# A selective-scan layer whose drives and whose input convolution are made on TensorE from diagonal matrices

### Which function is being tuned?

```python
xz = hidden_states @ in_proj_w
x, z = jnp.split(xz, 2, axis=-1)
xpad = jnp.pad(x, ((0, 0), (D_CONV - 1, 0), (0, 0)))
acc = jnp.zeros_like(x)
for k in range(D_CONV):
    acc = acc + conv_w[:, k] * xpad[:, k:k + seqlen, :]
x = jax.nn.silu(acc + conv_b)
dt_low, Bm, Cm = jnp.split(x @ x_proj_w, [DT_RANK, DT_RANK + D_STATE], axis=-1)
dt = jax.nn.softplus(dt_low @ dt_proj_w + dt_bias)
...
def step(h, inp):
    u_t, dt_t, B_t, C_t = inp
    dA = jnp.exp(dt_t[:, :, None] * A)
    dBu = dt_t[:, :, None] * B_t[:, None, :] * u_t[:, :, None]
    h = dA * h + dBu
    y_t = jnp.einsum('bdn,bn->bd', h, C_t)
    return (h, y_t)
...
y = jnp.swapaxes(y, 0, 1) + D_param * x
y = y * jax.nn.silu(z)
return y @ out_proj_w
```

### What was edited?

In the input stage GpSimd makes 16 diagonal matrices of the taps, TensorE convolves by four products into one PSUM bank (with the moving tile shifted by one token for each tap), and ScalarE's silu reads that bank and adds the bias. TensorE also turns B to tokens by channels for each chunk; the bf16 parts are gone.

In the scan every drive is a product: for each of 8 blocks of 128 tokens, transposed du (stationary) times a diagonal matrix with B of one state on its diagonal (moving). The diagonals are made once for a batch and state, by ScalarE or VectorE. ScalarE writes the decay into a ring of five buffers, VectorE scans in place, GpSimd multiplies by C in place, and TensorE sums from there. The skip term D*x becomes a first product into the sum. Seven of the diagonals lie where x of the residual was kept, so x is loaded in pairs of row tiles and loaded again at the end.

```diff
+            def convolve(q, m):
+                h = q % HB
+                bank_free("k", q, m)
+                pe.wait_ge(x_copied, MT * q + m + 1)
+                for tap in range(NTAP):
+                    mm = pe.matmul(PS[:, bank_of("k", q, m), :], tap_diag[:, m, tap, :],
+                                   xpad[:, m, h * CH + tap:h * CH + tap + CH], start=tap == 0, stop=tap == NTAP - 1)
+                mm.then_inc(conv_psum, 1)
+
...
+            def turn_b(c):
+                pe.wait_ge(xd_copied, c + 1)
+                bank_free("b", c, 0)
+                for i in range(TC):
+                    mm = pe.transpose(PS[:, bank_of("b", c, 0), i * NBC:(i + 1) * NBC], xd[0:NBC, c % 2, i * P:(i + 1) * P],
+                                      ident[0:NBC, 0:NBC])
+                mm.then_inc(bT_psum, 1)
+
...
-                act.activation(xc[:, q % XS, m, :], conv[:, m, :], ACT.Silu).then_inc(silu_x, 1)
+                act.activation(xc[:, q % XS, m, :], PS[:, bank_of("k", q, m), :], ACT.Silu,
+                               bias=cbias[:, m:m + 1]).then_inc(silu_x, 1)
...
+                    op = act.activation(early.diag[:, state, t, :], ident[:, :], ACT.Copy, scale=early.bT[:, t, state:state + 1])
...
-            def convolve(q, m):
-                h = q % HB
-                acc = PS[:, CBANK, :]
-                for tap in range(NTAP):
-                    src = xpad[:, m, h * CH + tap:h * CH + tap + CH]
-                    if tap == 0:
-                        dve.wait_ge(x_copied, MT * q + m + 1)
-                        if q or m:
-                            dve.wait_ge(conv_step, NTAP * (MT * q + m))
-                        dve.tensor_scalar(acc, src, taps[:, m, 0:1], cbias[:, m:m + 1],
-                                          ALU.mult, ALU.add).then_inc(conv_step, 1)
-                    else:
-                        dve.wait_ge(conv_step, NTAP * (MT * q + m) + tap)
-                        if tap == NTAP - 1 and q:
-                            dve.wait_ge(silu_x, MT * (q - 1) + m + 1)
-                        dve.scalar_tensor_tensor(out=conv[:, m, :] if tap == NTAP - 1 else acc, in0=src,
-                                                 scalar=taps[:, m, tap:tap + 1], in1=acc, op0=ALU.mult,
-                                                 op1=ALU.add).then_inc(conv_step, 1)
-
...
+            taps_loads.wait(pool)
+            for m in range(MT):
+                for tap in range(NTAP):
+                    pool.tensor_scalar(tap_diag[:, m, tap, :], ident[:, :], taps[:, m, tap:tap + 1], None, ALU.mult
+                                       ).then_inc(taps_made, 1)
...
+RING = 5
+DIAG_DVE_FIRST = (3, 5, 7, 9, 11, 13, 15)
+DIAG_DVE = (2, 5, 8, 11, 14)
+IN_X = 7
...
+        def diag(s):
+
+            if s < EARLY_DIAGS:
+                return early.diag[:, s, :, :]
+            if s < EARLY_DIAGS + IN_X:
+                k = 4 * (s - EARLY_DIAGS)
+                return X[:, k:k + 4, :].rearrange("p a (i x) -> p (a i) x", x=P)
+            return diag_own[:, s - EARLY_DIAGS - IN_X, :, :]
+
+        def row_pair(j):
+
+            k = 4 * IN_X + 2 * (j % 2)
+            return X[:, k:k + 2, :]
 
...
+            def drive(u):
+
+                b, m, s = u // (MT * NST), u // NST % MT, u % NST
                 G = b * MT + m
+                if u >= 2:
+                    pe.wait_ge(scanned, u - 1)
+                if s == 0:
+                    pe.wait_ge(duT_made, HALVES * (G + 1))
+                if m == 0:
+                    if s in plan.by_act[b]:
+                        pe.wait_ge(diag_act, plan.act_count(b, s))
+                    else:
+                        pe.wait_ge(diag_dve, plan.dve_count(b, s))
+                for t in range(TPB):
+                    half, i = divmod(t, TPB // HALVES)
+                    mm = pe.matmul(PS[:, drives(s) + half, i * P:(i + 1) * P], duT[G % 2][:, t, :], diag(s)[:, t, :],
+                                   start=True, stop=True)
+                mm.then_inc(driven, 1)
+
+            def turn_du(G, half):
+
                 if half == 0:
-                    pe.wait_ge(dt_in[m % 2], 32 * (2 * b + m // 2 + 1))
-                if m == 0 and half == 0:
-                    pe.wait_ge(bT_made, b + 1)
-                else:
-                    pe.wait_ge(duT_made, HALVES * G + half)
+                    pe.wait_ge(du_in, 16 * (G + 1))
+                pe.wait_ge(duT_made, HALVES * G + half)
                 for i in range(TPB // HALVES):
                     t = half * TPB // HALVES + i
-                    mm = pe.transpose(PS[:, TB, i * P:(i + 1) * P], du[m % 2][:, t * P:(t + 1) * P], ident[:, :])
+                    mm = pe.transpose(PS[:, TB, i * P:(i + 1) * P], du[:, t * P:(t + 1) * P], ident[:, :])
                 mm.then_inc(duT_psum, 1)
 
...
-            def turn_scaled(b, m, s, u):
-                pe.wait_ge(scanned, u - 1)
-                for half in range(HALVES):
-                    pe.wait_ge(scaled_made, HALVES * (NA * (b * MT + m) + by_act(s)) + half + 1)
-                    for i in range(TPB // HALVES):
-                        mm = pe.transpose(PS[:, (s % 2) * HALVES + half, i * P:(i + 1) * P],
-                                          scaled[:, half * TPB // HALVES + i, :], ident[:, :])
-                    mm.then_inc(act_bu, 1)
-
-            def broadcast_b(b, m, s, u, first_two):
-                if by_pool(s) is not None:
-                    return
-                if by_act(s) is not None:
-                    turn_scaled(b, m, s, u)
-                    return
-                if not first_two:
-                    pe.wait_ge(scanned, u - 1)
...
+            def skip_term(G):
+
+                if G == 0:
+                    pe.wait_ge(d_made, MT)
+                else:
+                    pe.wait_ge(yz_done, G)
+                pe.wait_ge(xc_in, 16 * (G + 1))
                 for i in range(HALVES):
-                    mm = pe.matmul(PS[:, (s % 2) * HALVES + i, :], pick[:, BY_DVE.index(s), :],
-                                   bc_parts[:, bass.ds(b * SEQ + i * BANK, BANK)], start=True, stop=True)
-                mm.then_inc(b_psum, 1)
-
-            def sum_states(b, m, s):
-                u = unit(b, m, s)
-                if s == 0 and not (isinstance(b, int) and b == 0 and m == 0):
-                    pe.wait_ge(y_read, b * MT + m)
-                pe.wait_ge(hC_done, u + 1)
+                    mm = pe.matmul(PS[:, YB + i, :], d_diag[:, G % MT, :], xc[:, i * BANK:(i + 1) * BANK],
+                                   start=True, stop=False, skip_group_check=True)
+                mm.then_inc(xc_used, 1)
+
+            def sum_states(u):
+                s = u % NST
+                if s == 0:
+                    skip_term(u // NST)
+                pe.wait_ge(weighed, u + 1)
                 for i in range(HALVES):
-                    mm = pe.matmul(PS[:, YB + i, :], ident[:, :], hC[:, u % NHC, i * BANK:(i + 1) * BANK],
-                                   start=s == 0, stop=s == NST - 1, skip_group_check=True)
+                    mm = pe.matmul(PS[:, YB + i, :], ident[:, :], ring[:, u % RING, i * BANK:(i + 1) * BANK],
+                                   start=False, stop=s == NST - 1, skip_group_check=True)
                 mm.then_inc(summed, 1)
 
...
+            drive(0)
+            for u, b, m, s in units():
+                if u + 1 < UNITS:
+                    drive(u + 1)
+                if u >= LAG:
+                    sum_states(u - LAG)
+                if s in (TURN, TURN + 1) and u // NST + 1 < BATCH * MT:
+                    turn_du(u // NST + 1, s - TURN)
...
+            def decay(u):
+                G, s = divmod(u, NST)
+                if u >= RING:
+                    act.wait_ge(summed, u - RING + 1)
+                if s == 0:
+                    act.wait_ge(dt_in[G % 2], 16 * (G // 2 + 1))
+                act.activation(ring[:, u % RING, :], dt[G % 2][:, :], ACT.Exp, scale=a_neg[:, G % MT, s:s + 1]).then_inc(decayed, 1)
+
...
+            def make_diag(b, s, t):
+
+                if t == 0 and b:
+                    act.wait_ge(driven, (MT * b - 1) * NST + s + 1)
+                op = act.activation(diag(s)[:, t, :], ident[:, :], ACT.Copy, scale=bT[:, b * TPB + t, s:s + 1])
+                if t == TPB - 1:
+                    op.then_inc(diag_act, 1)
+
+            decay(0)
+            decay(1)
+            for t in range(TPB):
+                make_diag(0, 2, t)
...
-                dve.tensor_tensor(pair_of(s), du[m % 2][:, :], pair_of(s), ALU.mult).then_inc(dve_bu, 1)
-
...
+            def scan(u):
+                dve.wait_ge(decayed, u + 1)
+                dve.wait_ge(driven, u + 1)
+                drive = PS[:, drives(u % NST):drives(u % NST) + HALVES, :].rearrange("p a n -> p (a n)")
+                own = ring[:, u % RING, :]
+                dve.tensor_tensor_scan(own, own, drive, 0.0, ALU.mult, ALU.add).then_inc(scanned, 1)
+
```

(194 more changed lines are left out.)

439 lines of the change are left out of this document (155 added, 284 removed).

### What does the profiler show before the change?

One profiled execution on the slowest core, in us unless ns is written; L12 is line 12 of the kernel. 1 busy time (PEld: TensorE's weight loads), 2 busy tenths in 40 slices (PEclk: granted clock), 3 DMA queues, 4 the chain that ended last, 5 costly groups with the idle time before them and its releaser, 6 DMA issues. The chain is left out here.

```text
span 2519.8 us, 34697 instructions
## 1 busy us (share of the span) xinstructions
PE 2231.9 (89%) x11166; PEld 1307.0 (52%) x11167; DVE 1775.4 (70%) x2696; ACT 1327.1 (53%) x2550; POOL 1379.7 (55%) x1040
## 2 busy tenths in 40 slices
PE   8894888988988989499995699999998569999998
PEld 3342444544544545399993434434444336666666
DVE  7998999999999999655556888989895751111100
ACT  5777887787787786322223536666665211111110
POOL 1545999899899896277765413333333123334332
PEclk9997999999999999699997879999999779999999
DMA  5457346025025022644447623333321603333322
GB/s 167 151 188 252 101 141 200 17 84 200 18 84 201 17 67 68 212 72 71 72 62 161 132 54 80 74 78 69 78 53 57 202 27 83 69 70 71 74 51 26
DMA packets 160819, 248.95 MB, mean 99 GB/s; under 512 B 33233, under 2 KB 105745, under 8 KB 160530
## 3 DMA queue, kind: packets, MB, share of 16 engines
q1 hardware_dynamic: 131394, 208.02, 27.0%
q0 software_dynamic: 29280, 39.11, 9.5%
HBM read 161.08 MB, written 90.57 MB: 100 GB/s over the span
## 5 line engine op out<-in xcount | busy, mean ns | idle before, releaser
L1266 POOL TENSOR_TENSOR scan_hC<-scan_h,scan_c_all 128x1024 f32<-128x1024 f32 x256 | 612.4, 2416 | 65.6 <-DVE scan_h L1121 64.6
L1121 DVE TENSOR_TENSOR_SCAN scan_h<-scan_dA,banks 128x1024 f32<-128x1024 f32 x224 | 504.6, 2275 | 21.9 <-ACT scan_dA L1043 13.3
L896 PE MATMUL banks<-scan_hC,all_ident 128*128 128x512 f32 x1024 | 486.5, 599 | 26.4 <-DVE scan_xc L1128 26.4
L2397 ACT ACTIVATE attn_pt<-banks 128x1024 f32<-128x1024 f32 (+3 forms) x384 | 290.9, 811 | 169.3 <-PE banks L2345 167.4
L1036 ACT ACTIVATE scan_scaled<-mamba_duT,mamba_bT 128x128 f32<-128x128 f32 x1024 | 311.9, 387 | 21.9 <-PE banks L873 21.5
L2288 POOL TENSOR_SCALAR_AFFINE_SELECT attn_pt<-attn_pt 128x256 f32<-128x256 f32 x256 | 102.6, 407 | 330.0 <-ACT attn_pt L2397 326.5
L896 PEld LDWEIGHTS banks<-scan_hC,all_ident 128*128 128x128 f32 x1024 | 185.1, 191 | 179.4 <-issue 129.2
L3133 DVE TENSOR_TENSOR ffn_y<-banks,ffn_gates 128x512 f32<-128x512 f32 x31 | 21.5, 692 | 328.5 <-PE banks L2872 321.7
L3184 POOL DMA_INDIRECT out<-ffn_y,ffn_ids x64 | 105.3, 1645 | 268.5 <-DVE ffn_y L3133 257.3
L2419 DVE TENSOR_REDUCE attn_m_lo<-banks 128x1 f32<-128x512 f32 (+3 forms) x368 | 225.2, 655 | 27.8 <-PE banks L2310 21.9
L2310 PE MATMUL banks<-attn_K,attn_Q 96*128 96x512 bf16 (+3 forms) x768 | 233.1, 341 | 6.6 <-DVE attn_mask L2409 6.0
(11 more groups left out here) (350 smaller groups left out, 3830.1 us busy)
## 6 DMA issues: line engine op xcount, KB each, us to landing
scan_c_all<-scratch_bc SPq DMA_DIRECT2D x64, 512.0 KB, 5.5
ffn_w<-in_e_w SPq DMA_DIRECT2D x16, 1024.0 KB, 5.3
attn_Q<-scratch_q SPq DMA_DIRECT2D x96, 128.0 KB, 4.0
scratch_x<-front_xc SPq DMA_DIRECT2D x8, 1024.0 KB, 5.7
scratch_z<-front_zs SPq DMA_DIRECT2D x8, 1024.0 KB, 7.6
scan_xc<-scratch_x SPq DMA_DIRECT2D x16, 512.0 KB, 3.7
scan_zs<-scratch_z SPq DMA_DIRECT2D x16, 512.0 KB, 4.6
scratch_o<-attn_ot SPq DMA_DIRECT2D x16, 512.0 KB
```

Source lines behind the costliest of these rows:

```text
L896: mm = pe.matmul(PS[:, YB + i, :], ident[:, :], hC[:, u % NHC, i * BANK:(i + 1) * BANK], start=s == 0, stop=s == NST - 1, skip_group_check ...
L1121: dve.tensor_tensor_scan(h[:, u % NH, :], decay, drive, 0.0, ALU.mult, ALU.add).then_inc(scanned, 1)
L1266: pool.tensor_tensor(hC[:, u % NHC, :], h[:, u % NH, :], c_all[:, s, :], ALU.mult).then_inc(hC_done, 1)
L2397: act.activation(pt[:, at % 4, 2 * pair:2 * pair + 2, 0:width], PS[:, ST + 2 * pair:ST + 2 * pair + 2, 0:width], ACT.Exp, scale=HD ** -0.5 ...
```

### How long did it take before?

| | us |
|---|---|
| median of 3 runs | 2522.69 |
| lowest, highest | 2521.8, 2523.89 |
| span of the profiled execution | 2519.8 |

### What happened to the run time?

The kernel now needs 14.9% more time.

| | before | changed |
|---|---|---|
| median, us | 2522.76 | 2896.85 |
| lowest, highest, us | 2521.8, 2523.89 | 2895.76, 2899.36 |
| span of the profiled execution, us | 2519.8 | 2894.0 |

The changed kernel is slower: its time is 1.1489 times the old one, 95% interval 1.1472 to 1.1505. Here are the first parts of the page of the changed kernel.

A forecast was written before the change was run, and what follows sets the result against it. The prediction took TensorE to bound the scan in place of VectorE. The old 2523 us plus 285 for the scan and 100 for the input stage gave 2908 us; it predicted 2905 us, in the range 2835 to 2985.

The forecast's parts named there:

- TensorE becomes the bound of the scan, in place of VectorE: Scan: TensorE, at 3.76 us for each of 256 units, replaces VectorE as the bound, adding 285 us against 754 us.
- An f32 product of 128 columns costs 0.123 us for each of its two instructions: Scan: eight f32 products are sixteen instructions at 0.123 us each, 1.97 us for a unit.
- The sum costs 0.448 us an instruction: Scan: four TensorE instructions for the two halves of a unit's sum, 4 x 0.448 = 1.79 us.
- the rarer products: Scan, on TensorE: about 29 us for the skip term, 50 for the output products, 17 for turning du.
- 1059 us at most: Scan: TensorE's upper total, 963 us for 256 units plus skip term, output products and turning of du.
- the full clock would give about 1000 us: Scan: TensorE's total would be some 1000 us at the full clock, against 1059 us at most.
- 1039 (754 + 285): Scan: the old 754 us plus the 285 us that TensorE as the new bound was said to add.
- The convolution adds 115 us to TensorE in the input stage: Input stage: 256 more instructions at 0.448 us, 115 us, about a quarter hidden by TensorE's idle 29 us: 100 us more.
- The sum, 2908 us, of which 2905 was made: Whole kernel: 2523 + 285 + 100 = 2908 us, given as a forecast of 2905 us.
- The way to the other side: Scan: 128-column products run as fast as one instruction, VectorE's 2.5 us sets the unit; about 2410 us; faster 0.03.

### Why was the prediction right, and which of its terms were off?

The main cause of the measured 374 us is that the change moves elementwise work to TensorE as f32 products with diagonal matrices, on an engine with little idle time left. TensorE's time for f32 products then sets the scan (230 us longer) and most of the input stage (146.5 us longer, 46 of them waits and the slow matmuls behind them). In the scan each of 256 units needs eight f32 products of 128x128x128 for the drive. In the trace each is two matmul instructions 0.111 us apart, 1.78 us for a drive, and behind them come the four instructions of the sum, 1.72 us. That makes 3.50 us for a unit, and with TensorE's rarer products 3.83 us on average (980.2 us over 256) where a unit took 2.93 us before (750.0 us over 256). TensorE was busy for 978 of 980 us. With the same products in bf16 (their diagonals in a buffer of their own), nothing altered in the order of work, a drive took 0.45 us, and the scan 694 us instead of 980. This is the run that shows the cause in the scan. In the input stage it is the run with VectorE's convolution put back: the first scan started at 229.3 us instead of 379.3, and at 232.8 us in the old kernel.

Point by point:

- *TensorE becomes the bound of the scan, in place of VectorE.* Right. VectorE's scans waited 293 us for the drives, and TensorE's sums waited 0.0 us. TensorE's drives waited 4.0 us in all for a scan that had to free their banks, so the two pairs of banks taken in turn were no bound either.
- *An f32 product of 128 columns costs 0.123 us for each of its two instructions, by the expert stage of the old kernel.* Right in kind, 10% high. The rate was worked out as the busy time of a group over its count. In the changed scan that quotient is 0.122 us too (109.3 us over 896 in one of its groups), while the starts are 0.111 us apart. In the expert stage of the old kernel the starts were 0.112 us apart as well. So it was the way of reading that was off: the instruction ran at the same pace in both. The Trainium skill, "FP8 and Floating Point Precision", section TensorE Precision Notes, states that true FP32 takes four passes through the array. The trace agrees: 0.22 us for an f32 product against 0.056 us for one in bf16, four times.
- *The sum costs 0.448 us an instruction.* Also slightly high; the starts are 0.43 us apart. The prediction priced a unit at 3.76 us where 3.50 was measured, and the rarer products at 96 us where they took 84: 1059 us at most. It noted that the full clock would give about 1000 us, and then took 1039 (754 + 285), a value between the two for which it gave no reason. The scan took 980.2 us at a granted clock of 1.00, so this term was 230 us and not 285. This is the term that was mis-sized most.
- *The convolution adds 115 us to TensorE in the input stage, of which its idle 29 us hide about a quarter: 100 us more.* The step does not add up: 115 less a quarter is 86. The mechanism was right, the size too small: the first scan started 146.5 us later. Missing was a new mutual wait. The convolution lies on TensorE between the projections and the turning of the next rows; ScalarE stood idle for those rows (6.71 us), then did the logarithms, and TensorE waited for the silu behind them (5.75 us in each of five chunks, 2.25 us in two): 33 us of waits in all, and 13 us of slow matmuls behind them. With the logarithms and two silus of ScalarE moved ahead of the copy of those rows, the kernel took 2850.4 us, 46 us less, and the first scan started 99.7 us later than in the old kernel. That meets the 100 us of the forecast, though not its working: 256 instructions 0.43 us apart are 110 us, of which only 7 to 10 were hidden (10 against the old kernel's start of the scan, 7 against the start with VectorE's convolution put back).
- *The sum, 2908 us, of which 2905 was made.* Measured 2896.85. That it is so near is luck: two errors have opposite signs, 55 us too much for the scan and 46 us too little for the input stage. The time lies inside the range of 2835 to 2985, but the sum was not right in every step.
- *The way to the other side: products of 128 columns as fast as one instruction each, so that VectorE's 2.5 us set the pace, 640 us of scan and about 2410 us in all.* It did not come, and its price was too low. The 2410 us left out the prediction's own 100 us for the input stage (2523 less 754 plus 640 is 2409). With bf16 products, one instruction each, a unit took 2.71 us on average (694.2 over 256), not 2.5, and the first scan started 143 us later than in the old kernel, so the time was 2610 us.

The two parts add up. With VectorE's convolution put back the kernel took 2743.3 us: 153.5 us of the loss belong to the convolution, about 223 us to the scan, and the scan took 980.2 us in both. What was open besides TensorE's own time was the ring in place, with five buffers for decay, scan, product and sum. With four buffers the kernel took 2901.0 us, only 4.1 us more, and the scan 984.5 us, so the ring is not what holds the scan.

VectorE's and GpSimd's savings were real, but bought nothing. In the scan VectorE had 88 us less work, and GpSimd 63 us less, but neither lay on the path any more: TensorE had been busy for 679 of 750 us before the change, so it had 71 us to give and was asked for about 300. Its products for the drives went from 199 us (141.0 of transposes, 57.5 of products that spread B) to 497 us.

### What carries over to other kernels?

Before a multiplication is moved to TensorE as a product with a diagonal matrix, price it by type: an f32 product of 128x128x128 was 0.22 us here, one in bf16 0.056 us, and eight f32 ones cost TensorE 1.78 us to replace, in 6 of the 16 states, a multiplication of 128x1024 that took VectorE 1.21 us. In the view of VectorE's groups in the old scan, with busy us and mean ns, its rows read:

```profile
L1107 DVE TENSOR_TENSOR banks<-scan_du,banks 128x1024 f32<-128x1024 f32 x48 | 58.1, 1209 | 0.0
L1107 DVE TENSOR_TENSOR banks<-mamba_du,banks 128x1024 f32<-128x1024 f32 x47 | 56.8, 1208 | 0.0
```

Set that price against the idle time of TensorE in that stage, not against the busy time of the engine that is relieved. Price a matmul by the step from start to start in a stream, not by the group's busy time over its count. The old trace had that step for the product in question, in its first expert stage, where sixteen instructions take 1.79 us (1100.71 to 1102.50):

```profile
1100.71 1.95 PE L1578 MATMUL banks<-ffn_xgT,ffn_w_own 128*128 128x128 f32 x16
1102.50 1.89 PE L1589 MATMUL banks<-moe_w,ffn_hidT 128*128 x8
```

And when work is put into a queue between two engines that serve each other in turn, look again at the order on both: here 46 of 374 us came from one copy that stood ahead of the logarithms and two silus.

### What did the runs show of the hardware that was not expected?

A new weight load for each 128 columns cost next to nothing beside the f32 matmuls. A load is listed with 192 ns, and yet load and matmul pairs followed each other every 0.111 us, and in bf16 (98 ns listed) every 0.056 us. The f32 instructions of 512 columns, with one load for four times the columns, took 0.43 us, or 0.1075 us for 128 columns: 3% less.

After the wait of 5.75 us TensorE ran at half speed. The view gives busy us, instructions and the granted clock of four stretches of one chunk: the full one, the wait, the burst behind it, and the rest.

```profile
125.00:146.70 21.70, 21.70 (x57) 9.72 (x56) 6.00 (x9) 9.13 (x14) 0.00 (x0) 1.00 0.26 97
146.70:152.40 5.70, 0.02 (x1) 0.00 (x0) 0.69 (x1) 5.64 (x9) 3.46 (x3) 0.84 0.01 1
152.40:157.60 5.20, 5.13 (x7) 2.19 (x8) 0.00 (x0) 1.20 (x3) 5.20 (x6) 0.52 0.54 200
157.60:169.00 11.40, 11.40 (x30) 4.88 (x28) 0.00 (x0) 2.44 (x5) 3.31 (x5) 1.00 0.27 97
```

The clock was 1.00 (2.4 GHz) before the wait, 0.52 (close to the lower level of 1.2 GHz) for the 5.2 us behind it, and 1.00 again from there. Behind each of the five long waits the eight matmuls took 5.99 to 6.27 us, at a granted clock of 0.57 to 0.60; the two waits of 2.25 us were followed by eight matmuls in 3.70 us, at 1.00. With ScalarE's order altered, and the waits gone, a middle chunk ran at 1.00 throughout. The Trainium skill, "TensorE: Matmul & The Clock Gate", section HAM oscillation — how this bites in real kernels, describes such a kernel, in which each wait of TensorE makes the next burst start slow; the trace agrees for the five long waits. So a wait of 5.75 us cost about 8.3 us here, with the 2.5 us that the eight matmuls behind it took longer.
